# One normalisation of the first node stage moved from GpSimd to ScalarE

**Trace summary.** How to read it: one execution, slowest core, us unless ns; L and a number is a source line. 1 busy time by engine, 2 the same in 40 slices (tenths; PEclk the granted TensorE clock), 3 DMA queues, 4 the chain that set the end, 5 groups by cost and what they waited for, 6 DMA issues and landing times. The chain is left out here.

```text
span 4513.9 us, 73295 instructions
## 1 busy us (share of the span) xinstructions
PE 3330.5 (74%) x19317; PEld 2710.4 (60%) x19317; DVE 3010.3 (67%) x10661; ACT 1202.6 (27%) x2191; POOL 3282.5 (73%) x2418
## 2 busy tenths in 40 slices
PE   6768888679965388888984888888653587767654
PEld 1466777556765377777773555555653576767653
DVE  8878888656632289999995666665654455555554
ACT  0112222223300034444442444444000344443000
POOL 3788878778668766776765777775787888886687
PEclk9878888767755589999997777777555556666555
DMA  9456655733211155555554888886222333332221
GB/s 325 122 104 117 118 120 116 77 79 76 60 24 27 31 177 185 192 189 191 191 186 125 228 227 227 231 228 179 61 58 47 84 79 79 79 77 54 59 59 46
DMA packets 600954, 556.86 MB, mean 123 GB/s; under 512 B 441520, under 2 KB 488358, under 8 KB 600051
## 3 DMA queue, kind: packets, MB, share of 16 engines
q1 hardware_dynamic: 377425, 383.29, 29.8%
q0 software_dynamic: 198400, 95.15, 12.4%
q10 hardware_dynamic: 24994, 77.00, 5.2%
HBM read 344.50 MB, written 249.89 MB: 132 GB/s over the span
## 5 line engine op out<-in xcount | busy, mean ns | idle before, releaser
L1389 POOL DMA_INDIRECT l_x<-x_table,l_idx x400 | 510.9, 1277 | 208.3 <-issue 111.1
L1389 POOL DMA_INDIRECT l_x<-out_dram,l_idx x400 | 528.2, 1321 | 131.1 <-issue 108.8
L520 POOL DMA_INDIRECT x_table<-l_tot,l_to x200 | 401.1, 2006 | 103.8 <-issue 56.8
L1172 POOL TENSOR_TENSOR n_c<-n_x,n_mean 128x768 f32<-128x768 f32 x196 | 288.0, 1469 | 226.6 <-PE n_pt L1239 140.1
L259 DVE BATCH_NORM_STATS2 l_st<-l_x 125x6 f32<-125x96 f32 x1000 | 174.3, 245 | 355.6 <-DMA l_x<-out_dram,l_idx 229.3
L615 PEld LDWEIGHTS l_plook<-deg_h,l_hot 128*125 128x125 f16 x3200 | 317.0, 152 | 89.2 <-issue 89.0
L615 PE MATMUL l_plook<-deg_h,l_hot 128*125 128x196 f16 x3200 | 325.9, 269 | 38.9 <-DVE l_sq L733 25.6
L502 POOL DMA_INDIRECT l_x<-in_x_dram,dst_i x200 | 250.7, 1253 | 139.1 <-DMA l_x<-in_x_dram,dst_i 75.6
L873 POOL DMA_INDIRECT out_dram<-l3b_o,l3b_idx x200 | 251.6, 1258 | 111.1 <-issue 101.0
L873 POOL DMA_INDIRECT out_dram<-l2b_x,l2b_idx x200 | 251.8, 1259 | 110.0 <-issue 107.2
L873 POOL DMA_INDIRECT agg_table<-l1b_h,l1b_idx x200 | 254.4, 1272 | 91.7 <-issue 59.7
(11 more groups left out here) (265 smaller groups left out, 8855.8 us busy)
## 6 DMA issues: line engine op xcount, KB each, us to landing
n_x<-x_table SPq DMA_DIRECT2D x194, 384.0 KB, 3.0
x_table<-in_x_dram SPq DMA_DIRECT2D x16, 2343.8 KB
n_ag<-agg_table SPq DMA_DIRECT2D x97, 384.0 KB, 4.2
x_table<-n_x SPq DMA_DIRECT2D x97, 384.0 KB
f_table<-n_f ACTq DMA_DIRECT2D x97, 384.0 KB
n_ft<-f_table SPq DMA_DIRECT2D x97, 384.0 KB
out_dram<-n_x SPq DMA_DIRECT2D x97, 384.0 KB, 5.9
agg_table<-zeros ACTq DMA_DIRECT2D x48, 768.0 KB, 4.2
```

Source lines behind the costliest of these rows:

```text
L520: pool.indirect_dma_start(x1, bass.IndirectOffsetOnAxis(ap=to[g % R][:, u:u + 1], axis=0), TOT[g % R][:, u, :], None, compute_op=ALU.add). ...
L1172: pool.tensor_tensor(C[k][0:P, 0:G, :], src[at.slot][0:P, 0:G, :], over_row(T.mean, P, a, G), ALU.subtract).then_inc(s_d, 1)
L1389: pool.indirect_dma_start(X[at.slot][:, h * GT + u, :], None, table, bass.IndirectOffsetOnAxis(ap=idx[at.slot][:, h, u:u + 1], axis=0)).th ...
```

**Starting point.**

| what | value |
| --- | --- |
| time, median of 3 runs | 4519.23 us (4516.45 to 4535.53) |
| the profiled execution's own time | 4515.98 us |
| its span | 4513.9 us |
| TensorE busy | 3330.5 us (74%) |
| VectorE busy | 3010.3 us (67%) |
| ScalarE busy | 1202.6 us (27%) |
| GpSimd busy | 3282.5 us (73%) |

**Computes.**

```python
edge_index = jnp.stack([src, dst])
h = jnp.maximum(_layernorm(x, axis=-1), 0.0)
x = x + _L0_gnn_ref(h, edge_index, 100000)
h = jnp.maximum(_layernorm(x, axis=-1), 0.0)
x = x + _L1_gnn_ref(h, edge_index, edge_attr_17, ...)
h = jnp.maximum(_layernorm(x, axis=-1), 0.0)
x = x + _L2_gnn_ref(h, edge_index, edge_attr_4, ...)
h = jnp.maximum(_layernorm(x, axis=-1), 0.0)
x = x + _L3_gnn_ref(h, edge_index, edge_attr_96, ...)
return x
```

**Change tried.** C1, the normalised x1, is made by ScalarE in place of GpSimd: eight activations per block, one for each group of 96 features, with 1/deviation as the scale column, `-mean * 1/deviation` as the bias column, and the relu in the same pass. They stand in ScalarE's list behind the square root of the current block and ahead of the store of F, for the block one step behind. VectorE makes the bias columns in one more 128x8 operation per block, between the reciprocal and the signal that the norms are ready. H1's copy out of PSUM no longer applies a relu. GpSimd keeps the normalisation of x2.

```diff
--- before.py
+++ after.py
@@ -1102,6 +1102,7 @@
             F = [sb(f"n1_f{k}", [D, NG, NP], c=c) for k in range(R)]
 
             norm = [Norm(f"n1{k}", c, NP, 2 * NG) for k in range(2)]
+            shift = [sb(f"n1_shift{k}", [NP, NG], c=c) for k in range(2)]
             LAG = 3
             pT1 = pb("n1_pt1", [D, 2, 512], c)
             pZ = pb("n1_pz", [NP, 2, 512], c)
@@ -1109,7 +1110,7 @@
             pF = pb("n1_pf", [D, 2, 512], c)
             s_one, s_vs = sem("n1_ones"), sem("n1_steps")
             s_x, s_a, s_st, s_fst = ring_sems("n1_x_loaded"), ring_sems("n1_agg_loaded"), ring_sems("n1_stored"), ring_sems("n1_f_stored")
-            s_var, s_root, s_m, s_d1, s_c1, s_t1, s_h1, s_z, s_x2 = (sem(f"n1_{n}") for n in ("variances_ready", "roots_ready", "norms_ready", "c1_centred", "c1_ready", "c1_turned", "h1_ready", "z_made", "x2_ready"))
+            s_var, s_root, s_m, s_c1, s_t1, s_h1, s_z, s_x2 = (sem(f"n1_{n}") for n in ("variances_ready", "roots_ready", "norms_ready", "c1_ready", "c1_turned", "h1_ready", "z_made", "x2_ready"))
             s_d2, s_c2, s_t2, s_h2, s_f, s_fr, s_fs = (sem(f"n1_{n}") for n in ("c2_centred", "c2_ready", "c2_turned", "h2_ready", "f_made", "f_relu", "f_counted"))
 
             def parts(at):
@@ -1177,8 +1178,6 @@
                     def step(at):
                         ready(pool, s_m, at)
                         seen(pool)
-                        if is_item(at, NB):
-                            normalise(at, norm[at.pair()], 0, X, C1, s_d1, s_c1, s_t1)
                         o = at.back(LAG)
                         if is_item(o, NB):
                             normalise(o, norm[at.pair()], NG, X2, C2, s_d2, s_c2, s_t2)
@@ -1201,7 +1200,7 @@
                             turned(o, pT2, H2, ACT.Relu, s_t2, s_f, s_h2)
                         o = at.back(2)
                         if is_item(o, NB):
-                            turned(o, pT1, H1, ACT.Relu, s_t1, s_z, s_h1)
+                            turned(o, pT1, H1, ACT.Copy, s_t1, s_z, s_h1)
                         o = at.back(LAG + 2)
                         if is_item(o, NB):
                             P, G = shape(o)
@@ -1218,6 +1217,15 @@
                             for P, a, z in parts(at):
                                 last = act.activation(w[0:P, 5, a:z], w[0:P, 4, a:z], ACT.Sqrt, bias=eps_col[0:P, :], scale=1.0 / D)
                             last.then_inc(s_root, 1)
+                        o = at.back(1)
+                        if is_item(o, NB):
+                            P, G = shape(o)
+                            k = o.pair()
+                            ready(act, s_m, o)
+                            free(act, s_t1, o, 2)
+                            for g in range(G):
+                                last = act.activation(C1[k][0:P, g, :], X[o.slot][0:P, g, :], ACT.Relu, bias=shift[k][0:P, g:g + 1], scale=norm[k].rstd[0:P, g:g + 1])
+                            last.then_inc(s_c1, 1)
                         o = at.back(LAG + 3)
                         if is_item(o, NB):
                             P, G = shape(o)
@@ -1311,6 +1319,11 @@
                             for P, a, z in parts(at):
                                 me.done(v.reciprocal(T.rstd[0:P, a:z], T.w[0:P, 5, a:z]))
                             me.settle()
+                            if is_item(at, NB):
+                                P, G = shape(at)
+                                free(v, s_c1, at, 2)
+                                me.done(v.scalar_tensor_tensor(shift[at.pair()][0:P, 0:G], T.mean[0:P, 0:G], -1.0, T.rstd[0:P, 0:G], ALU.mult, ALU.mult))
+                                me.settle()
                             v.sem_inc(s_m, 1)
                     pipeline(v, NB, LAG + 3, step, me)
 
```

**Outcome.** The kernel now needs 1.3% less time.

| what | before | after |
| --- | --- | --- |
| time, median | 4523.39 us (4516.45 to 4535.53, 4 runs) | 4462.69 us (4458.78 to 4471.12, 4 runs) |
| profiled execution, its time and span | 4515.98, 4513.9 us | 4471.12, 4469.0 us |
| the stage, from its first load's issue to the next stage's | 1577.2 to 2431.2, 854.0 us | 1585.5 to 2382.3, 796.8 us |
| blocks in 1900 to 2300 us (transposes by 16), time of one | 48.5, 8.25 us | 53, 7.55 us |

The ratio is 0.9865, with a 95% interval of 0.9838 to 0.9893: 61 us less, where 26 were forecast. The time lies just inside the range, and the gain is more than twice the one forecast. The profiled executions place it: the stage is 57.2 us shorter, and 98 blocks at 0.70 us would be 69 us, of which the stage's start and end give some back.

A forecast was written before the change was run, and what follows sets the result against it. The prediction took ScalarE's new loop to bound the first node stage: 8.25 to 7.95 us a block, 0.3 us for 98 blocks, 29 us, or 26 allowing for the stage's ends. It forecast 4493 us, range 4460 to 4542.

The forecast's parts named there:

- such stalls: VectorE, first node stage: its stalls of about 1.4 us behind GpSimd's passes should go once GpSimd needs about 3 us a block.
- Three engines close the loop together: First node stage before the change, 8.25 us a block: TensorE 90% busy and waiting for GpSimd, VectorE nearly as full.
- TensorE's 25 us of waiting for GpSimd in 400 us: TensorE before its transposes: about 0.5 us a block lost to GpSimd's second pass, expected to go with the change.
- C1's eight passes: ScalarE, between square root and next copies: 463 ns each by estimate, 3.7 us end to end, 2.9 expected with partial overlap.
- the way to a slower kernel: C1's passes on ScalarE don't overlap: 3.7 us, loop 8.75 us, time 4568 us; slower by over 0.5% given 0.18.
- the loop through ScalarE: New loop in the first node stage, said to set the pace at 7.95 us a block, just above TensorE's 7.75.
- The copies to F's end: Part of ScalarE's loop, from the copies to the end of F's relu: 4.47 us a block.
- Square root and handoffs between engines: Parts of ScalarE's loop: square root 0.31 us, handoffs about 0.25 us a block.
- TensorE's step without the wait for GpSimd: TensorE in the first node stage: would need 7.75 us a block without that wait, against 8.25 with it.
- ScalarE ends VectorE's gain early: First node stage after the change: ScalarE sets the pace at 7.95 us a block and ends most of VectorE's gain.

**Why the gain was more than twice the forecast.**

The main cause, outright: in the kernel before, VectorE alone set the pace of the first node stage, and 1.74 us of its 8.25 us a block (1,024 nodes) were waits behind GpSimd's passes over 128x768: a scaling that took 1409 ns and takes 175 ns now, a sum that took 698 and takes 187. It had no other room, as its other gaps stand behind its own operations. With C1, the normalised x1, made on ScalarE half of those passes are gone and the rest are through in time; the stage then runs at 7.55 us a block and is 57.2 us shorter, of 61 us measured (4523.4 to 4462.7 us). Taking away nothing but the waits gives the same: with VectorE's six small operations written as reductions, the halving and squaring in them left out, GpSimd's four passes kept and ScalarE given nothing, the kernel took 4465 us against 4534 (ratio 0.984). Giving GpSimd two idle passes a block to do in the changed kernel took it back to 4550 us.

- The forecast read that VectorE's scaling starts 0.09 us after a GpSimd pass and ends with it, and said that such stalls would go: right, though it did not name the sum, whose waits were 0.51 us of the 1.74. The Trainium skill, SBUF — State Buffer, section "Who interferes with whom", says that VectorE and GpSimd share one pair of ports, which an instruction of two-port mode holds to its end, and that an operation with two inputs in SBUF contends with GpSimd's reads, one like `tensor_scalar` can when it enters such a mode, and `tensor_reduce` never does. The traces agree: the sum and the scaling end 0.03 to 0.05 us after GpSimd's pass, and reductions with as many results run in 0.2 us each in the middle of one.
- "Three engines close the loop together": wrong. TensorE's 25 us of waiting for GpSimd in 400 us was slack. With GpSimd's two jobs exchanged that wait was 0.1 us and the time 4528 us against 4527; TensorE then waited 45.0 us of those 400 for ScalarE's copies, where it had waited 16.1.
- C1's eight passes, put at 2.9 us: right, 2.96. They follow each other every 0.36 us, as a pass of 456 ns starts about 0.1 us before the recorded end of the one ahead of it. So the way to a slower kernel, 3.7 us without overlap, did not come. The Trainium skill, ScalarE: Activation LUTs, section "What ACT_TABLE_LOAD costs", gives 186 ns and 0.833 ns a column, 93 ns for each column operand and 93 ns of overlap, by estimate 452 and 359 ns here; the trace agrees.
- The step that failed is the size of the loop through ScalarE, square root, C1, copies and F's relu, put at 7.95 us a block (its terms as written add to 7.93). Seven blocks in a row took 7.59 us each. The copies to F's end were sized rightly, 4.47 us forecast and on average; C1 to the start of the copies took 3.03. Square root and handoffs between engines were put at 0.56 us and took 0.09: the overlap that was allowed between C1's passes stands elsewhere in the loop too, as the square root starts about 0.1 us before the recorded end of F's relu and C1 as much before that of the square root, and the forecast added full durations and handoffs instead. At the 53 blocks in 400 us, 7.55 us each, the loop was 0.40 us too long; for 98 blocks that is 39 us, and the gain forecast was 35 us too small.
- TensorE's step without the wait for GpSimd was put at 7.75 us: also too high, and by the forecast's own sum it would have held the gain to at most 49 us even with ScalarE's loop sized rightly. With one GpSimd pass left out, and ScalarE waiting 2.9 us a block for the transposes, it was 7.55, its wait for a copy of ScalarE's included. Why it is 0.2 us shorter than 8.25 less the 0.5 waited is not shown; TensorE's recorded busy time fell with it, from 7.40 to 7.22 us a block.
- That ScalarE ends VectorE's gain early: right, but not ScalarE alone. Two more ScalarE passes a block cost the changed kernel 59 us (4521 us), 0.60 of the 0.72 us they take. Moving C1 ahead of F's relu in ScalarE's list gained nothing by itself (4464 us), since TensorE's step, with its wait for ScalarE's copy of H2 (the transposed x2 that F is made of), stands at 7.55 us too. With the making of F taken one step later as well it fell, to 7.02 us a block and 4409 us (ratio to the kernel before 0.975).

**What to carry to other kernels.**

Look at small VectorE operations whose duration is far above that of their neighbours of the same size, and at whether they end when a GpSimd pass ends: here such time was recorded as busy but was a wait, and one-input reductions, or a GpSimd pass less, took it away without moving work to another engine. Size a loop through one engine by the distances between starts that a trace shows for such operations, not by adding durations and an allowance for handoffs. Where two loops stand at the same pace, loosen both before judging either.

**What was not expected of the hardware.**

- The waits of VectorE depend on the kind of operation. Beside running GpSimd passes the statistics kept their 245 ns and the addition with one input in PSUM its 552, and reductions took 190 to 196 ns; the sum of two SBUF tiles rose from 187 to 698 ns on average and the scaling from 175 to 1409.
- GpSimd paid nothing for it: its passes took 1.47 us on average in every kernel here, with 8.25, 7.55 or 8.51 us a block. Only VectorE's operations were stretched.
- VectorE's busy share told the opposite of its room: 92% before, with 1.74 us a block of it waiting, and 80% after (319.54 of 400 us) at a faster pace.
